# A two-block conditioned transformer on one core: the written-out order laid out with measured durations and a clock model, and in every batch the first head group's rows made by ScalarE and VectorE

**Trace summary.** How to read it: one execution, slowest core, us unless ns; L and a number is a source line. 1 busy time by engine, 2 the same in 40 slices (tenths; PEclk the granted TensorE clock), 3 DMA queues, 4 the chain that set the end, 5 groups by cost and what they waited for, 6 DMA issues and landing times.

```text
span 307.8 us, 6240 instructions
## 1 busy us (share of the span) xinstructions
PE 273.6 (89%) x2336; PEld 155.6 (51%) x2336; DVE 209.4 (68%) x390; ACT 191.7 (62%) x301; POOL 103.5 (34%) x212
## 2 busy tenths in 40 slices
PE   8998889988999989999998877879988988997486
PEld 3585544322235524363555644747644644555386
DVE  7467979768469999877316988485645599731573
ACT  2262457876875389976874579246737866982271
POOL 6857480650001550101065130230954243331100
PEclk9995959999899999999999999799979999999869
DMA  5730000000000000000000000000000000000001
GB/s 144 218 110 0 2 0 0 3 0 2 0 2 0 2 0 0 3 1 2 0 2 0 2 0 2 0 3 3 1 2 0 2 2 2 0 13 29 1 2 38
DMA packets 5585, 4.58 MB, mean 15 GB/s; under 512 B 762, under 2 KB 5121, under 8 KB 5556
## 3 DMA queue, kind: packets, MB, share of 16 engines
q1 hardware_dynamic: 5556, 4.18, 4.9%
HBM read 3.59 MB, written 0.59 MB: 14 GB/s over the span
## 4 chain that ended last, share of the span: by engine, by line
PE 57%; POOL 12%; DVE 11%; ACT 10%; issue 6%; POOLq 0%; ACTq 0%; DVEq 0%
PE OB L1318 12%; PE banks L1358 7%; PE banks L1269 6%; PE banks L1252 6%; PE banks L1296 5%; ACT probs L931 5%; DVE negm L1103 5%; POOL rowsT L814 4%; POOL rowsT L810 3%; PE banks L1224 3%; PE banks L1215 3%; PE banks L1225 3%; PE banks L1325 2%; DVE hn L1043 2%; POOL rowsT L812 2%
## 5 line engine op out<-in xcount | busy, mean ns | idle before, releaser
L1103 DVE TENSOR_REDUCE negm<-banks 128x2 f32<-128x1024 f32 (+2 forms) x112 | 124.9, 1142 | 40.2 <-PE banks L1280 20.9
L931 ACT ACTIVATE probs<-banks 128x1024 f32<-128x1024 f32 (+1 forms) x112 | 104.7, 968 | 32.1 <-PE banks L1296 25.2
L1318 PE MATMUL OB<-probs,V 128*10 128x512 f32 (+3 forms) x512 | 56.3, 526 | 2.1 <-POOL probs L844 1.8
L1269 PE MATMUL banks<-KS,QS 54*128 54x512 bf16 (+3 forms) x256 | 42.7, 356 | 7.3 <-DVE negm L1103 3.4
L1296 PE MATMUL banks<-QS,KS 56*128 56x512 bf16 (+3 forms) x256 | 39.0, 344 | 4.6 <-ACT probs L931 2.2
L844 POOL TENSOR_SCALAR_AFFINE_SELECT probs<-probs 128x512 f32<-128x512 f32 x32 | 22.7, 713 | 46.6 <-ACT probs L931 46.4
L1252 PE MATMUL banks<-identb,rowsT 128*128 128x128 bf16 x384 | 32.0, 236 | 5.9 <-POOL rowsT L814 3.1
L1252 PEld LDWEIGHTS banks<-identb,rowsT 128*128 128x128 bf16 x384 | 24.8, 106 | 17.5 <-issue 14.8
L835 POOL CAST rowsT<-negm 128x16 bf16<-128x16 f32 x16 | 4.9, 307 | 77.6 <-DVE negm L1103 77.5
L1269 PEld LDWEIGHTS banks<-KS,QS 54*128 54x128 bf16 x256 | 11.4, 94 | 35.7 <-issue 11.3
L1296 PEld LDWEIGHTS banks<-QS,KS 56*128 56x128 bf16 x256 | 11.0, 94 | 33.6 <-issue 14.9
(11 more groups left out here) (128 smaller groups left out, 435.7 us busy)
## 6 DMA issues: line engine op xcount, KB each, us to landing
X<-in_x SPq DMA_DIRECT2D x2, 288.0 KB, 3.5
out<-X SPq DMA_DIRECT2D x8, 72.0 KB, 1.6
xh<-in_L_cond_W_ada SPq DMA_DIRECT2D x2, 216.0 KB
xh<-in_L_cond_Wa SPq DMA_DIRECT2D x1, 432.0 KB
at<-in_L_cond_W_fc SPq DMA_DIRECT2D x1, 288.0 KB
xh<-in_L_cond_W SPq DMA_DIRECT2D x1, 288.0 KB
w_fc<-in_L_cond_W_fc SPq DMA_DIRECT2D x1, 288.0 KB
w_fc<-in_L_cond_W SPq DMA_DIRECT2D x1, 288.0 KB
```

Of the source, the lines that this page charges most:

```text
L931: nc.scalar.activation(e, s, ACT.Exp, scale=SCALE).then_inc(bank_free[BANK[item]], 1)
L1103: nc.vector.tensor_reduce(m, s, AX.X, ALU.max, negate=True).then_inc(bank_free[BANK[item]], 1)
L1269: ins = nc.tensor.matmul(o[:, i * w:(i + 1) * w], QS[b][rows, h // 2 + pair, qt * P:(qt + 1) * P], KS[b][rows, h // 2 + pair, 0:w], start= ...
L1318: ins = nc.tensor.matmul(OB[CT * j:CT * j + VW, q0:T], V[b][:, kt, h + j, :], probs[:, kt % 2, j, q0:T], start=(kt == 0), stop=(kt == NT - 1))
```

**Old kernel.**

| | us |
|---|---|
| median of 3 runs | 308.7 |
| lowest, highest | 306.44, 309.07 |
| the profiled execution | 309.5 |
| its span, first to last instruction | 307.8 |
| mean granted PE clock in the span | 0.95 |

**Task.**

```python
shift_msa, scale_msa, gate_msa, shift_mlp, scale_mlp, gate_mlp = split(silu(cond) @ W_ada + b_ada, 6)
h = layernorm(x) * (1 + scale_msa) + shift_msa
q, k, v = h @ W_qkv + b_qkv                 # 16 heads of 9 channels
p = softmax(q k^T / 3)                      # block 0: all 512 keys; block 1: causal
x = x + gate_msa * ((p @ v) @ W_proj + b_proj)
h = layernorm(x) * (1 + scale_mlp) + shift_mlp
x = x + gate_mlp * (act(h @ W_fc1 + b_fc1) @ W_fc2 + b_fc2)   # FF = 576; block 0: gelu, block 1: silu
```

**Modification.** It has two halves. In every batch the first group's rows are now made as they were for layer 0 batch 0: ACT makes the second copies (four copies and two casts), DVE the middle and low parts, and POOL makes the other twelve heads' after DVE is done. And the order is planned anew: with other costs, other entries in HASTE and READING, a HANDOVER per engine, agate of layer 0 ahead of the other weight items, and a model of PE's clock in the planner, which doubles the PE costs where it takes the clock to be low and places fills anywhere in the program (FILL_UNTIL is beyond its end) where a planned gap is at least 450 ns.

```diff
@@ head_items, WEIGHTS
-            + [("qk", l, b, t) for t in range(NT)] + ([("split", l, b, 0)] if (l, b) == (0, 0) else [])
+            + [("qk", l, b, t) for t in range(NT)] + [("split", l, b, 0)]
...
-WEIGHTS = ([("acol", 0, 1), ("wsplit", 0, 1), ("wsplit", 1, 1), ("acol", 1, 0), ("acol", 1, 1)]
-           + [("agate", l, b) for l in range(L) for b in range(B)])
+WEIGHTS = ([("acol", 0, 1), ("agate", 0, 0), ("agate", 0, 1), ("wsplit", 0, 1), ("wsplit", 1, 1),
+            ("acol", 1, 0), ("acol", 1, 1), ("agate", 1, 0), ("agate", 1, 1)])
@@ steps(): costs in ns (PE, reader)
-    cost = {"acol": (950, 350), "agate": (980, 370), "v": (980, 310), "proj": (980, 370), "fc2": (1230, 220)}
+    cost = {"acol": (1340, 270), "agate": (1340, 440), "v": (985, 300), "proj": (1010, 370), "fc2": (1230, 230)}
...
-              ("acol", 0, 1): 20000, ("agate", 0, 0): 30000}
+              ("acol", 0, 1): 16500, ("agate", 0, 0): 16500, ("acol", 1, 0): 23000}
...
-                add(stream, "POOL", item, 3700, ("DVE", item), 30000)
+                add(stream, "POOL", item, 3150, ("DVE", item), 28000)
...
         elif kind == "split":
-            add("side", "ACT", item, 1400, ("ACT", ("qk", l, b, NT - 1)))
-            add("side", "DVE", item, 1300, ("DVE", ("qk", l, b, NT - 1)))
+            add("side", "ACT", item, 1430, ("DVE", ("qk", l, b, NT - 2)), ("ACT", ("qk", l, b, NT - 1)))
+            add("side", "DVE", item, 1000, ("DVE", ("qk", l, b, NT - 1)))
...
-            parts = range(1, 2) if (l, b) == (0, 0) else range(2)
-            for p in parts:
-                add("split", "POOL", ("split", l, b, p), 5600 if p else 2600, ("DVE", ("qk", l, b, NT - 1)))
+            add("split", "POOL", ("split", l, b, 1), 6450, ("DVE", ("split", l, b, 0)))
...
-        add("shift", "POOL", ("msplit", g), 700, ("DVE", last_max(g)))
+        add("shift", "POOL", ("msplit", g), 520, ("DVE", last_max(g)))
...
-                    add("gather", "POOL", ("tri", g, t), 800, ("ACT", ("scores", g, u)))
+                    add("gather", "POOL", ("tri", g, t), 600, ("ACT", ("scores", g, u)))
@@ the planner's numbers
-HASTE = {'head': (8000, 0, 18000, 0), 'tail': (0, 0, 0, 0), 'gather': (-7000, 0, 0, 0), 'shift': (7000, 0, 5000, 0)}
-HANDOVER = 160
+HASTE = {'head': (-1000, 0, 0, -8000), 'tail': (0, 25000, -9000, 0), 'gather': (-3000, 0, 0, -5000), 'shift': (1000, 1000, 16000, 20000)}
+HANDOVER = {"PE": 225, "ACT": 180, "DVE": 150, "POOL": 190}
...
-READING = {'weights': 5000, 'side': 300000, 'strips': 0, 'shift': 5000, 'gather': 5000}
+READING = {'weights': 300000, 'side': 20000, 'strips': 20000, 'shift': 60000, 'gather': 5000}
...
-FILL_FROM, FILL_BELOW, FILL_SHARE, FILL_NS, AROUND, FILL_UNTIL = 500, 0.6, 0.8, 216, 1700, 40000
+FILL_FROM, FILL_SHARE, FILL_UNTIL = 450, 0.7, 330000
@@ plan(): filled_in() is gone; at every PE item instead
+            idle_from = max([free["PE"], OPENED] + [left_at(old) for old in olds])
+            if item[0] != "pv" and start < FILL_UNTIL:
+                n = clock.fill(idle_from, start)
+                if n:
+                    order["PE"].append(("fill", n, item))
+            ns = clock.run(start, cost[engine, item], item, mode(item) != last)
@@ new class Clock, its two calls
+    def run(self, start, ns, item, change):
+        ns = ns * (2 if self.slow(start) else 1) + (SWITCH if change else 0)
+        self.note(start, ns, WORK.get(item[0], 0.95) * ns / (2 if self.slow(start) else 1))
+        return ns
...
+        each = 427 if self.slow(start) else 216
+        count = int((FILL_SHARE if start > 30000 else 0.92) * (end - start) // each)
+        if count:
+            self.note(start, count * each, count * 213)
+        return count
@@ POOL, split
-                    if (l, b) == (0, 0):
-                        pool.wait_ge(first_split, 2)
+                    pool.wait_ge(first_split, 2 * (l * B + b) + 2)
@@ ACT, split: the same for every (l, b)
-                    act.wait_ge(high_ready, REST[("qk", 0, 0, NT - 1)])
+                    act.wait_ge(high_ready, REST[("qk", l, b, NT - 1)])
...
-                        nc.scalar.copy(slots(0, slice(0, NT), which, MIDDLE_AGAIN[which], slice(0, HG)),
-                                       rest[0][:, :, which, 0:HG, :]).then_inc(first_high, 1)
+                        nc.scalar.copy(slots(b, slice(0, NT), which, MIDDLE_AGAIN[which], slice(0, HG)),
+                                       rest[b][:, :, which, 0:HG, :]).then_inc(first_high, 1)
@@ DVE, qk in layer 1
                         dve.wait_ge(split_ready, SPLITS[("split", 0, b, 1)])
+                        dve.wait_ge(first_high, 2 * b + 2)
@@ DVE, split
-                    released(dve, ("qk", 0, 0, NT - 1))
+                    released(dve, ("qk", l, b, NT - 1))
...
+                        left = rest[b][:, :, which, heads, :]
+                        link(nc.vector.tensor_copy(slots(b, slice(0, NT), which, MIDDLE, heads), left))
+                        nc.vector.tensor_tensor(slots(b, slice(0, NT), which, LOW[which], heads), left,
+                                                slots(b, slice(0, NT), which, MIDDLE, heads), ALU.subtract).then_inc(first_split, 1)
@@ PE, kT and qT
-                        if (l, b, h) == (0, 0, 0):
-                            pe.wait_ge(first_high, 1 if kind == "kT" else 2)
-                            pe.wait_ge(first_split, 1 if kind == "kT" else 2)
-                            pe.wait_ge(slots_ready, 1)
+                        if h == 0:
+                            n = 2 * (l * B + b) + (1 if kind == "kT" else 2)
+                            pe.wait_ge(first_high, n)
+                            pe.wait_ge(first_split, n)
+                            pe.wait_ge(slots_ready, b + 1)
```

More of the change, by code:

```diff
@@ L176, in steps @@
             add(stream, "ACT", item, 2000, loaded.get(item, 0))
-            add(stream, "POOL", item, 3500, ("ACT", item))
+            add(stream, "POOL", item, 2900, ("ACT", item))
         elif kind == "stats":
@@ L199, in steps @@
             if k:
-                add("side", "DVE", item, (1500 if r else 1070) * size, ("ACT", item))
+                add("side", "DVE", item, (1600 if r else 1070) * size + 130 * (size < 1), ("ACT", item))
         elif kind == "qk":
@@ L230, in steps @@
                     item, p = (kind, l, b, h), int(h > 0)
-                    ready = ([("ACT", ("split", 0, 0, 0)), ("DVE", ("split", 0, 0, 0))] if (l, b, p) == (0, 0, 0) else
+                    ready = ([("ACT", ("split", l, b, 0)), ("DVE", ("split", l, b, 0))] if p == 0 else
                              [("POOL", ("split", l, b, p))])
@@ L342, in plan, with left_at @@
     bank, before, holder = {}, {}, [(None, None)] * BANKS
-    began, last = [], "all"
+    last = "all"
+    def left_at(item):
+        end = done.get((reader_of(item), item))
+        return None if end is None else end + HANDOVER[reader_of(item)]
+    clock = Clock()
     while any(at[q] < len(items) for q, items in queues.items()):
@@ L364, in plan @@
                     need = 2 if item[0] in PAIRED else 1
-                    left = [None if i is None else done.get((reader_of(i), i)) for i, _ in holder]
+                    left = [None if i is None else left_at(i) for i, _ in holder]
                     holds = [s == stream and i is not None and (t is None or t > start)
@@ L394, in plan @@
         at[engine, stream] += 1
-        change = SWITCH if engine == "PE" and mode(item) != last else 0
-        free[engine] = done[engine, item] = start + change + cost[engine, item]
-        order[engine].append(item)
         if engine == "PE":
+            olds = {holder[n][0] for n in k if holder[n][0]}
+            idle_from = max([free["PE"], OPENED] + [left_at(old) for old in olds])
[4 more added lines that the diff above has]
+            ns = clock.run(start, cost[engine, item], item, mode(item) != last)
             last = mode(item)
-            olds = {holder[n][0] for n in k if holder[n][0]}
-            began.append((start, free[engine], item, max([done[reader_of(old), old] for old in olds], default=0)))
             if k:
@@ L405, in plan, with __init__, slow, note @@
                 holder[n] = (item, stream)
-    order["PE"] = filled_in(order["PE"], began)
+        else:
+            ns = cost[engine, item]
+        free[engine] = done[engine, item] = start + ns
+        order[engine].append(item)
     return order, bank, before
-def rows_used(item):
-    return {"pv": 0.9, "acol": 0.2, "agate": 0.4, "max": 0.8, "scores": 0.8}.get(item[0], 1.0)
-def filled_in(order, began):
-    fills = {}
-    for n, (start, end, item, freed) in enumerate(began):
-        gap_from = max(began[n - 1][1] if n else OPENED, freed + HANDOVER)
-        gap = start - gap_from
-        if gap < FILL_FROM or item[0] == "pv" or start > FILL_UNTIL:
-            continue
-        used = sum(max(0, min(e, start + AROUND) - max(s, start - gap - AROUND)) * rows_used(i)
```

(27 more changed lines are left out.)

33 lines of the change are left out of this document (17 added, 16 removed).

**Estimate beforehand.** PE was taken to bound the kernel, busy 273.6 of 307.8 us. Rows -4.0 and +1.5, clock -5.7, fills +1.2, order 0 sum to -7.0 against the profiled 309.5: 302.5 us, range 296 to 305.6.

**After the run.** New time over old: 0.972, so faster.

The kernel after takes 299.46 us (median of 4 executions, 298.56 to 300.42) against 308.27 of the kernel before on the same chip: ratio 0.972, 95% interval 0.967 to 0.978. The profiled execution took 300.42 us with a span of 298.7, so 9.1 us of span are to be explained.

The account below looks back on a forecast made before the run.

Parts of the forecast that it names:

- the likeliest case: Whole kernel: the forecast of 302.5 us, faster than 305.6 us, chance 0.61.
- The rows: First group's rows off POOL in three later batches: -4.0 us from PE's waits, +1.5 for new ACT and DVE work.
- The sharing of SBUF interfaces: VectorE's six added subtractions could slow POOL by 1.5 us, giving 304.0 instead of 302.5; left out of the sum.
- The end: Last fc1 and four transposes at full clock through fills in two gaps ahead: -2.0 us, between 0 and -2.5.
- 75.89, 195.36 and 226.08: Half-clock stretches starting at these us: one of the first two goes, -1.7 us; the third goes, -1.7 us.
- a new one: One half-clock stretch where the kernel before has none, from the reordering: +1.7 us, between 0 and +3.4.
- busy time less fills under 267.9 us: Sign in the profile after: the forecast is wrong if PE's busy time less fills stays above 267.9 us.
- The opening: Two half-clock stretches up to 45.18 us, PE filled by layer 0's gate products: -2.0 us, between 0 and -6.3.
- Misplaced fills: Five fills ahead of ready work on PE, 0.236 us each: +1.2 us.
- fills "all over the program": Sign in the profile after: fills on PE throughout the program, at 0.22 to 0.24 us each.
- The order as such: New costs, HASTE and READING changing PE's 34.2 us of idle: taken as 0, bounded by 4 us both ways.
- given back: Rival: time gained from waits returns as PE idle later; half the split's gain and the end stay, 307.0 us, chance 0.10.

Follow-up runs that it names:

- e5: Kernel before, its order kept item by item, only the first group's rows of the three later batches moved from POOL to ACT and DVE: 305.90 us.
- e6: Kernel after, its order kept item by item, but POOL makes the first group's rows of the three later batches again: 302.53 us.
- e3: Kernel after without the 21 fills after the opening, all else the same: 1.3 us lost.
- e7: Kernel before with 18 fills added in its two last gaps and ahead of the last fc1: 1.8 us won (2.1 by the ratio).
- e8: Kernel after planned with both tables of choice weights, HASTE and READING, put back to those of the kernel before: 309.80 us.
- e1: Kernel before's planner given the new split of the rows, which laid out another order everywhere: 314.39 us.
- e4: Kernel after with VectorE's norm of layer 0 batch 1 moved ahead and POOL's gated-weight products waiting for it: 298.63 us.
- e12: e4 with 11 more fills, six in the opening, two at 166 and three at 182.5 us: 295.90 us.
- e9: Kernel after replanned with one weight, holding back the head steps of layer 1's last batch, set from -8000 to 0: 304.01 us.
- e10: Kernel after replanned with one weight, holding back the MLP steps of layer 1's first batch, set from -9000 to 0: 306.69 us.

**Why the prediction was right, and where it was not.**

The direction and the size were right; the likeliest case, faster by over 1%, came. Of the 3.0 us by which the time lies below the forecast, 1.2 are the start of the sum: it counts from the profiled 309.5 us, and the median is 308.27. The sum itself, 7.0 us against 8.8 measured, holds errors that cancel in part, and one term that came out small by luck.

- **The rows, -2.5 (-4.0 and +1.5).** Right as a sum: -1.9 to -2.3 in the old order (e5), -3.1 in the new (e6, give or take two). POOL began 1.27 us after the last rest where 1.1 to 1.3 was forecast. How much of ACT's new work was exposed (+1.5) was not measured by itself. The sharing of SBUF interfaces by which the sum would have been 304.0 found nothing to act on, as assumed: in after's trace no instruction of POOL overlaps any of the new casts and subtractions of VectorE.
- **The end, -2.0.** Right: 1.3 (e3) to 2.1 (e7), and 0.111 us a matmul.
- **75.89, 195.36 and 226.08, -3.4 together, and +1.7 for a new one.** Right in kind, in the profiled execution: three went and one came, at 177 us. PE's busy time without fills fell by 4.1 us, where the terms of the clock said 5.7. The sign that was to tell this, busy time less fills under 267.9 us, was set wrong: it takes the fills out of after and not out of before. With before's 270.5 the mark is 270.5 - 5.7 = 264.8, and 266.4 misses it.
- **The opening, -2.0.** Wrong. The gate products "fill PE while POOL works there", I wrote; I asked what they do for PE and not what their other half, fourteen products on POOL, does to VectorE. They held its norm, PE idled 1.88 us, the clock was low for 13.6 us, and group 1 ended no earlier than before. What I weighed for the split, that GpSimd and VectorE get in each other's way, bore on this step instead, and the other way round: VectorE was held by POOL. The trace of before showed it, in the norm at 34.39, and I did not look there.
- **Misplaced fills, +1.2.** Too many: only three of the 22 new ones are outside gaps that the traces show, and e3 finds the late fills a gain as a whole. The forecast of fills "all over the program" was wrong; after the opening the plan has them in four places, three of these in the last 20 us.
- **The order as such, 0 within 4.** This is the weakest step. "Take 0, since the costs move towards the measured ones" priced the part that could be read, the costs, and the part that could not at nothing. e8 keeps the better costs and loses 2.0 us against before, in spite of split and end fills worth about 4; the weights are 10.3 us of difference. Beyond rows (-2.3) and end fills (-2.0) the rest of the change is worth 299.5 - (307.8 - 4.3) = -4.0 us. For that rest, the opening, the middle stretches, the new one, the misplaced fills and the order, the sum had -2.0 - 3.4 + 1.7 + 1.2 + 0 = -2.5. So the order as such cannot be told apart from the clock's terms in it; as an estimate, of the 4.1 us by which PE's work ran faster some 1.9 belong to the end and 2.2 to the middle, which leaves about 2 us of gain for the order. That is inside the bound, but the bound had no ground: e1 lies 8.5 us above e5 with the same work, and one changed weight costs 4.5 or 7.2 us. That 0 came so close is luck.

Of the rivals, none came. The nearest was "given back": part of e4's lead was, to a low stretch (3.4 us ahead, 1.6 left), and e12 took it back.

What stays open: why the clock falls at 26.90 in after, where PE had been busy without a gap (below); how far the gain of e9's and e10's numbers rests on each other; and what the three fills ahead of 177 us do, which were left out in e3 together with the others only.

**What to carry to other kernels.**

When an order of work is laid out anew, do not price it by the local edits: find where PE idles late in the program, and ask which work that nothing waits for (here the next batch's projections and an fc1) is being spent before that, since holding it back was worth 4.5 and 7.2 us. Test a local edit in the old order item by item, not through the planner, which turned 2 us of gain into 7 of loss. A few fills where PE is half idle ahead of heavy work gave 2.7 us for five matmuls; six others, in the opening, took a low stretch away and gave back only their own cost. And before an engine's work is moved, look in the trace for the one place where it already meets its new neighbour.

**What the runs showed of the hardware.**

- **VectorE held by POOL.** Four 128x144 fp32 instructions with SBUF operands took 4.60 us beside fourteen fp32 products of POOL in a row, 3.8 us of it in one, 2.24 us beside one product of 1.40 us, with 1.41 us in one, and 1.15 us ahead of all of them (e4). The long instruction ended about when POOL's last product did. The Trainium skill, GPSIMD Engine Reference, Key points, has GpSimd and VectorE share SBUF interfaces; this case's traces agree and show that it works both ways: POOL's corner took 2.09 instead of 0.64 us, VectorE's instruction 3.8 instead of 0.34.
- **The clock can fall with PE busy.** In the kernel after, the window ahead of the low stretch at 26.90:
```profile
23.50:26.90 3.40, 3.40 (x35) 2.39 (x34) 3.40 (x9) 0.27 (x1) 3.40 (x7) 0.99 0.00 0
```
It holds sixteen matmuls of two columns, 1.50 us of it. In e4 the clock fell at 37.75 us with PE busy for 3.33 of the 3.40 us ahead. At 184.50 in e4 and 290.93 in before PE was idle for much of the time ahead. No experiment here parts the two kinds.
- **The same program does not always get the same clock.** 23 executions of before in the third set: 303.46 us at a mean granted clock of 0.972, 310.01 at 0.945, 6.6 us of time for 0.027 of clock. So the number of low stretches in one profile is that of one execution. The kernel after lay between 0.971, its profile, and 0.983; e12, whose gaps are filled, had 0.994 in five of six executions, and they agree within 0.6 us.
